# Small attention: fp32 turned probabilities and fp32 products in place of fp16 parts

## The edit

The turned probabilities are one fp32 tile with four slots. It is filled by one copy of a bank, by ScalarE for even units and by VectorE for odd ones. VectorE no longer subtracts. The values are one fp32 tile of 33 columns a head, written by ScalarE alone. Each head's product for a unit is four fp32 matmuls (128x128 weights, 33 columns) in place of twelve fp16 ones. The helper `products` issues the three fp16 products at lines 509 to 511.

```diff
@@ -807,26 +807,41 @@
     GROUP = 2
 
     def __init__(self, m, S, PT, O, ident, scores, values, out):
-        super().__init__(m, S, PT, None, ident, scores, values, out, 1.0, lag=3)
-        self.O = O
+        self.S, self.PT, self.O, self.ident = S, PT, O, ident
+        self.scores, self.values, self.out, self.slots = scores, values, out, 4
+        self.prob = m.sb("prob", [P, 2, D])
+        self.turned = m.sb("turned", [P, self.slots, TT, P])
+        self.nmax = m.sb("head_nmax", [P, TT])
         self.rinv = m.sb("group_rinv", [P, 2, self.GROUP * TT])
+        self.scores_ready, self.max_ready, self.exp_done = m.sem("scores_ready"), m.sem("max_ready"), m.sem("exp_done")
+        self.turn_ready, self.pv_ready, self.rinv_ready = m.sem("turn_ready"), m.sem("pv_ready"), m.sem("rinv_ready")
+        self.copied = [m.sem(f"copied_{side}") for side in ("by_act", "by_dve")]
         self.group_out = m.sem("group_out")
 
     def credits(self, pool):
-        super().credits(pool)
-        pool.sem_inc(self.group_out, 2)
+        for s in (self.exp_done, self.turn_ready, self.group_out):
+            pool.sem_inc(s, self.CREDIT)
+        pool.sem_inc(self.pv_ready, self.slots)
+
+    def pe_turn(self, pe, t, u):
+        pe.wait_ge(self.exp_done, u + 1 + self.CREDIT)
+        if u >= 2:
+            pe.wait_ge(self.copied[u % 2], u // 2)
+        for s in range(TT):
+            mm = pe.transpose(self.PT[t % 2][:, s * P:(s + 1) * P], self.prob[:, t % 2, s * P:(s + 1) * P],
+                              self.ident)
+        mm.then_inc(self.turn_ready, 1)
 
     def pe_values(self, pe, h, t, u, groups):
-        self.pe_wait_copy(pe, u, self.CREDIT)
+        pe.wait_ge(self.copied[u % 2], u // 2 + 1)
         if h % self.GROUP == 0 and t == 0:
             pe.wait_ge(self.group_out, groups + h // self.GROUP + 1)
-        slot = self.turned[:, t % self.slots]
         bank, j = (h // self.GROUP) % 2, t * self.GROUP + h % self.GROUP
         for s in range(TT):
             v = self.values(h, s)
-            w = v[0].shape[-1]
-            mm = products(pe, self.O[bank][:, j * w:(j + 1) * w], (slot[:, 0, s, :], slot[:, 1, s, :]), v,
-                          s == 0, s == TT - 1)
+            w = v.shape[-1]
+            mm = pe.matmul(self.O[bank][:, j * w:(j + 1) * w], self.turned[:, t % self.slots, s, :], v,
+                           start=(s == 0), stop=(s == TT - 1))
         mm.then_inc(self.pv_ready, 1)
 
     def act_exp(self, act, t, u):
@@ -835,11 +850,25 @@
         act.activation(self.prob[:, t % 2, :], self.S[t % 2], ACT.Exp, bias=self.nmax[:, t:t + 1])\
            .then_inc(self.exp_done, 1)
 
+    def act_copy(self, act, t, u):
+        if u % 2 == 1:
+            return
+        act.wait_ge(self.turn_ready, u + 1 + self.CREDIT)
+        act.wait_ge(self.pv_ready, u + 1)
+        act.activation(self.turned[:, t % self.slots].rearrange("p s q -> p (s q)"), self.PT[0], ACT.Copy)\
+           .then_inc(self.copied[0], 1)
+
+    def dve_max(self, dve, t, u):
+        dve.wait_ge(self.scores_ready, u + 1)
+        dve.tensor_reduce(self.nmax[:, t:t + 1], self.S[t % 2], AX.X, ALU.max, negate=True).then_inc(self.max_ready, 1)
+
     def dve_copy(self, dve, t, u):
-        dve.wait_ge(self.copied_a, u + 1 + self.CREDIT)
-        slot = self.turned[:, t % self.slots]
-        dve.tensor_tensor(slot[:, 1].rearrange("p s q -> p (s q)"), self.PT[t % 2],
-                          slot[:, 0].rearrange("p s q -> p (s q)"), ALU.subtract).then_inc(self.copied_v, 1)
+        if u % 2 == 0:
+            return
+        dve.wait_ge(self.turn_ready, u + 1 + self.CREDIT)
+        dve.wait_ge(self.pv_ready, u + 1)
+        dve.tensor_copy(self.turned[:, t % self.slots].rearrange("p s q -> p (s q)"), self.PT[1])\
+           .then_inc(self.copied[1], 1)
 
     def dve_out(self, dve, h, t, u, groups):
         if h % self.GROUP < self.GROUP - 1 or t < TT - 1:
@@ -887,8 +916,7 @@
         wide = half[1].bitcast(F32)
         raw = wide[:, 0:2 * TT * D].rearrange("p (t j d) -> p t j d", t=TT, j=2)
         yh, yl = flat_parts(given)
-        vh, vl = m.sb("vh", [P, TT, H, DH + 2], F16), m.sb("vl", [P, TT, H, DH + 2], F16)
-        high_v = [vh[:, t, :, 0:DH] for t in range(TT)]
+        v32 = m.sb("v32", [P, TT, H, DH + 1])
         ssq = m.sb("ssq", [P, TT, 2 * H])
         rq = m.sb("rq", [P, TT, 2 * H])
 
@@ -930,14 +958,14 @@
         y_added = m.sem("y_added")
         x_added = m.sem("x_added")
         bank_free = m.sem("bank_free")
-        vh_ready, vl_ready = m.sem("vh_ready"), m.sem("vl_ready")
+        v_ready = m.sem("v_ready")
 
         hs = GroupedHeads(
             m, S=[bank[0][:], bank[1][:]], PT=[bank[2][:], bank[3][:]], O=[bank[4][:], bank[5][:]],
             ident=const["ident"][:],
             scores=lambda pe, s, h, t: pe.matmul(s, qT[:, h % 2, t * P:(t + 1) * P], kT[:, h % 2, :], start=True,
                                                  stop=True),
-            values=lambda h, s: (vh[:, s, h, 0:DH + 1], vl[:, s, h, 0:DH + 1]),
+            values=lambda h, s: v32[:, s, h, :],
             out=lambda g: O[:, g // 2, :].rearrange("p (t h d) -> p t h d", t=TT, h=4)[:, :, at(2 * (g % 2), 2), :])
         GROUPS = H // hs.GROUP
         qkv_bank = bank[4:6]
@@ -959,8 +987,7 @@
         @block.gpsimd
         def _(pool):
             hs.credits(pool)
-            pool.memset(vh[:, :, :, DH:DH + 2], 1.0).then_inc(sums_ready, 1)
-            pool.memset(vl[:, :, :, DH:DH + 2], 0.0).then_inc(sums_ready, 1)
+            pool.memset(v32[:, :, :, DH:DH + 1], 1.0).then_inc(sums_ready, 1)
             for j in range(len(split.pieces)):
                 if j == len(split.pieces) // 2:
 
@@ -997,8 +1024,8 @@
 
                 pe.wait_ge(lo4_again, (b + 1) * TT * 2)
                 turn_qk(0)
-                pe.wait_ge(sums_ready, 2)
-                pe.wait_ge(vl_ready, (b + 1) * TT)
+                pe.wait_ge(sums_ready, 1)
+                pe.wait_ge(v_ready, (b + 1) * TT)
 
                 def current(h, t, u):
                     if t == 0:
@@ -1055,7 +1082,7 @@
                 for n, (t, j) in enumerate(projections):
                     act.wait_ge(qkv_ready, b * 12 + n + 1)
                     if j == V_J:
-                        act.activation(high_v[t], by_head(out_of[n]), ACT.Copy, scale=XS * UNSCALE).then_inc(vh_ready, 1)
+                        act.activation(v32[:, t, :, 0:DH], by_head(out_of[n]), ACT.Copy, scale=XS * UNSCALE).then_inc(v_ready, 1)
                     else:
                         act.activation(raw[:, t, j, :], out_of[n][:], ACT.Copy, scale=UNSCALE).then_inc(bank_free, 1)
                         act.wait_ge(bank_free, b * first_v + n + 3)
@@ -1106,11 +1133,6 @@
             dve.wait_ge(gg_ready, 2)
 
             def batch(b, more):
-                def low_values(t):
-                    dve.wait_ge(vh_ready, b * TT + t + 1)
-                    dve.scalar_tensor_tensor(out=vl[:, t, :, 0:DH], in0=by_head(out_of[first_v + t]),
-                                             scalar=XS * UNSCALE, in1=high_v[t], op0=ALU.mult, op1=ALU.subtract).then_inc(vl_ready, 1)
-
                 for t in range(TT):
                     dve.wait_ge(square_ready, (b * TT + t + 1) * QK)
                     dve.tensor_reduce(ssq[:, t, :], tmp[:].rearrange("p a (h d) -> p (a h) d", d=DH), AX.X, ALU.add)\
@@ -1136,9 +1158,6 @@
                         slot = 2 if j == 0 else 1
                         dve.tensor_tensor(dst[:, t, :, slot, :], src, dst[:, t, :, 0, :], ALU.subtract)\
                            .then_inc(lo4_done, 1)
-
-                for t in range(TT):
-                    low_values(t)
 
                 def copy_k(h):
                     dve.wait_ge(qk_turned, b * H + h + 1)
```

## What the kernel has to compute

```python
xn = _rms_norm(x, g_norm) * (1.0 + scale) + shift
q, k, v = split_heads(xn @ W_qkv)          # 16 heads of 32
q, k = _rms_norm(q, g_q), _rms_norm(k, g_k)
attn = softmax(einsum('bhqd,bhkd->bhqk', q, k) * d ** -0.5)
o = einsum('bhqk,bhkd->bhqd', attn, v)
return o + o @ W_out
```

## Where the time went without the edit

| what | before |
|---|---|
| time, median of 3 runs | 1981.23 us (1976.17 to 1982.29) |
| profiled execution: its time, and the span of its slowest core | 1976.49 us, 1974.8 us |
| granted TensorE clock, mean of the cores | 0.982 to 0.988 |
| 210 to 300 us (inside the small attention): TensorE busy | 76.77 of 90 us |
| the same stretch: VectorE busy | 85.34 of 90 us |
| the same stretch: ScalarE busy | 77.58 of 90 us |
| the same stretch: granted TensorE clock | 0.99 |
| 46 to 52 us (top-k phase, only TensorE at work for the most part): granted clock | 1.00 |
| 210 to 300 us: TensorE's weight loads of the turns wait for the exponential | 27.8 us, 53 times |

### Its profile

One profiled execution on the slowest core, in us unless ns is written; L12 is line 12 of the kernel. 1 busy time (PEld: TensorE's weight loads), 2 busy tenths in 40 slices (PEclk: granted clock), 3 DMA queues, 4 the chain that ended last, 5 costly groups with the idle time before them and its releaser, 6 DMA issues. The chain is left out here.

```text
span 1974.8 us, 125425 instructions; the slowest of 8 cores (1959.5 to 1974.8 us)
## 1 busy us (share of the span) xinstructions
PE 1817.1 (92%) x52978; PEld 1558.3 (79%) x52978; DVE 1280.8 (65%) x8351; ACT 1086.4 (55%) x6529; POOL 128.2 (6%) x90
## 2 busy tenths in 40 slices
PE   3857788899999999999999999999999999798988
PEld 3223564799999999999999999999999999445655
DVE  4566893477777777777777777776666666535752
ACT  2225883566666666666666666665555555223532
POOL 1226900000000000000000000000000000300001
PEclk9999899999999999999999999999999999898999
DMA  6202200111111112221122121114200000113211
GB/s 203 81 0 69 62 2 1 34 54 54 45 53 54 54 43 54 54 54 44 54 54 52 46 54 54 54 44 130 73 1 1 1 1 1 45 43 117 75 43 54
DMA packets 62383, 99.21 MB, mean 50 GB/s; under 512 B 6131, under 2 KB 38899, under 8 KB 61686
## 3 DMA queue, kind: packets, MB, share of 16 engines
q1 hardware_dynamic: 62198, 97.39, 17.2%
HBM read 71.68 MB, written 25.69 MB: 49 GB/s over the span
## 5 line engine op out<-in xcount | busy, mean ns | idle before, releaser
L1433 PE MATMUL gru_sum_n<-gru_state_parts,w_hh_hi 128*128 128x32 f16 x8192 | 488.3, 176 | 0.0
L1422 PE MATMUL gru_sum_n<-gru_state_parts,w_hh_lo 128*128 128x32 f16 x8192 | 488.3, 176 | 0.0
L1422 PEld LDWEIGHTS gru_sum_n<-gru_state_parts,w_hh_lo 128*128 128x128 f16 x8192 | 348.9, 96 | 0.0
L1433 PEld LDWEIGHTS gru_sum_n<-gru_state_parts,w_hh_hi 128*128 128x128 f16 x8192 | 348.9, 96 | 0.0
L1422 PE MATMUL gru_sum_rb<-gru_state_parts,w_hh_lo 128*128 128x32 f16 x4096 | 264.4, 178 | 18.1 <-DVEq L1566 7.3
L1516 ACT ACTIVATE gru_reset_gate<-gru_r_in 128x2 f32<-128x2 f32 x512 | 106.2, 207 | 284.2 <-DVE gru_r_in L1571 284.2
L1433 PE MATMUL gru_sum_za<-gru_state_parts,w_hh_hi 128*128 128x32 f16 x4096 | 257.4, 176 | 0.7
L1422 PE MATMUL gru_sum_ra<-gru_state_parts,w_hh_lo 128*128 128x32 f16 x4096 | 257.4, 176 | 0.0
L1422 PE MATMUL gru_sum_za<-gru_state_parts,w_hh_lo 128*128 128x32 f16 x4096 | 257.2, 176 | 0.0
L1433 PE MATMUL gru_sum_ra<-gru_state_parts,w_hh_hi 128*128 128x32 f16 x4096 | 257.2, 176 | 0.0
L1422 PE MATMUL gru_sum_zb<-gru_state_parts,w_hh_lo 128*128 128x32 f16 x4096 | 257.1, 176 | 0.0
(11 more groups left out here) (327 smaller groups left out, 4279.8 us busy)
## 6 DMA issues: line engine op xcount, KB each, us to landing
gru_given_w<-in_L_cond_qkv_w SPq DMA_DIRECT2D x48, 256.0 KB, 4.1
w_qk_parts<-gru_parts_w SPq DMA_DIRECT2D x32, 256.0 KB, 2.9
gru_given_w<-in_L_cond_ffn_w SPq DMA_DIRECT2D x32, 256.0 KB, 3.9
w_parts<-gru_parts_w SPq DMA_DIRECT2D x32, 256.0 KB, 3.0
dit_w_qk<-w_qk_parts SPq DMA_DIRECT2D x16, 512.0 KB, 3.6
room<-w_parts SPq DMA_DIRECT2D x2, 4096.0 KB, 16.8
edge_ada_room<-in_L_cond_ada_w SPq DMA_DIRECT2D x4, 1024.0 KB, 12.6
w_v_parts<-gru_parts_w SPq DMA_DIRECT2D x16, 256.0 KB, 3.1
```

The lines of the kernel that those rows point to most:

```text
L1422: mm = pe.matmul(columns[:, j, 0], w_hh[1][:, k, c:c + P], parts[:, par, 0, k, :, LAST].broadcast_to([P, COPIES]), start=opens, stop=False ...
L1433: mm = pe.matmul(columns[:, j, :, 0:COPIES // 2], w_hh[0][:, k, c:c + P], parts[:, par, :, k, :, LAST].broadcast_to([P, 2, COPIES // 2]), ...
```

## Forecast, written ahead of the run

A nearly full VectorE and a loop over two units were taken to bound the small attention; fp32 products make the loop 2.72 + 0.54 = 3.26 us, the unit likeliest 1.69 us, 14 us more: 1995 us, range 1987 to 2005 us.

## Measured

Change in run time: +1.2%.

| what | before | after |
|---|---|---|
| time, median of 6 runs each | 1978.53 us (1976.17 to 1982.29) | 2008.12 us (1984.21 to 2051.31) |
| ratio after to before | | 1.0115 (95% interval 1.0059 to 1.0171) |
| profiled execution: its time | 1976.49 us | 2006.28 us |
| spans of the cores there | 1959.5 to 1974.8 us | 1974.3 to 2004.5 us |
| small attention, first to last turn, cores at full clock (0.98 to 1.00 from 210 to 300 us) | 92 us on all cores | 104.3 to 104.8 us, cores 4 to 7 |

The change made the kernel slower by about 1%. The ratio leaves out two executions after the change, 2025.95 and 2051.31 us, in which the cores of one die were slowed as a whole; in the median they are kept. The stage became longer by two things that the cores of one execution show side by side: its own work, and on some cores a lower clock.

The account below looks back on a forecast made before the run.

Parts of the forecast that it names:

- VectorE and a loop over two units bound the stage before: Small attention: VectorE's two 684 ns passes a unit, and a TensorE, VectorE, ScalarE loop of 2.7 us for two units.
- the relief cannot pay because the products sit in the loop: Small attention: VectorE falls to some 1.2 us a unit, ScalarE by about 0.3 us, but fp32 products lengthen the loop.
- The sum of the loop, 1.63 us a unit: Small attention after the change: 2.72 + 0.54 = 3.26 us for two units, with TensorE's own work about as long.
- A unit of 1.69 us, and 14 us more: Small attention: likeliest unit time after the change, 0.21 us more for each of 64 units.
- The price of an fp32 product: Small attention's products: 0.213 us apart, from (2.91 - 0.35) / 12 in the top-k phase.
- the total of 0.85 us for four: Small attention: four fp32 products a unit cost 0.85 us instead of 0.31 us for twelve fp16 ones.
- The 33 columns are hidden under the loads: Small attention's fp32 products: columns add no time beyond the weight loads; if they do, the kernel takes 2004 us.
- The range of 1987 to 2005 us: Whole kernel: forecast range around 1995 us, with chances faster 0.05, same 0.10, slower 0.85.

## Afterwards

### Why the prediction was right, and where a step was wrong

The main cause is the time of the fp32 products on TensorE. Four of them take 0.82 us a unit where twelve fp16 ones took 0.31 us, and with them TensorE, which had pauses, is busy 90 of 90 us: from first to last turn the small attention grew from 92 to 104.5 us at full clock. On the cores that the profiled execution slowed to a clock of 0.81, the same work took 118.4 us: of the 26.6 us by which core 0's small attention grew, 13 us are the products' at full clock and 13.6 us the lower clock's. Three kernels show the first part. Twenty more fp16 products a unit in the kernel before, with all else as it was, gave 104.4 us and 1.0077 of the time before. The fp32 products alone, with VectorE and ScalarE at their old load, gave 104.5 us and 1.0074. The new copies with four fp16 products a unit gave 82.8 us and 0.9954.

Point by point:

- *VectorE and a loop over two units bound the stage before; the relief cannot pay because the products sit in the loop.* Right in what it says of the relief, the work taken off VectorE and ScalarE: with the fp32 products the small attention took 104.5 us with it and without it. With it and four fp16 products, 0.10 us a unit where the twelve took 0.31 us, the small attention fell by 9 us; how that splits between the two was not measured. The sum of the loop, 1.63 us a unit, was taken as about as long as TensorE's own work, and the two do come out close: TensorE has no pause left, and its waits for the exponential fell from 27.8 to 6.1 us of 90.
- *A unit of 1.69 us, and 14 us more.* Right in size at full clock: 104.8 us over 63 steps is 1.66 us, and the change measured once more, in six of seven executions at full clock, was 1987.8 against 1974.61 us, 13 us. (0.21 us for 64 units is 13.4 us, which the prediction rounds up.)
- *The price of an fp32 product, read as 0.213 us from thirteen matmuls of the top-k phase at a granted clock of 1.00.* This step was wrong twice, and the two errors cancelled. An fp32 matmul leaves two records, so thirteen records were six and a half matmuls, 0.43 us each. And their durations, 333 ns a load and 352 ns a matmul, are those that the kernel with each fp32 product made in two, of 32 columns and of one, showed at a granted clock of 0.50; at 1.00 its loads took 192 ns. The 1.00 of the windows was no reading, since the trace lists no level of the clock for that phase; by these rows it ran at 0.50. At full clock a product of the change costs 0.205 us, half of 0.41 us. So the total of 0.85 us for four came close to the measured 0.82 us by luck.
- *The 33 columns are hidden under the loads.* Right: in the kernel with each product made in two, products of 32 columns and of one cost the same, 0.41 us at a clock of 0.50 and 0.21 us at 1.00.
- *The range of 1987 to 2005 us.* The median of all six runs, 2008.12 us, lies above it; the ratio of 1.0115 on 1978.53 us is 2001 us. That the second lies inside is in part luck, since what carries the time past the 13 us was not in the sum: the clock. In the profiled execution cores 0 to 3 ran the whole small attention at 0.81 and took 118.4 us in place of 104.8 us, and core 0 lost about 7 us more in the gate inputs, the phase behind it, at 0.79. The one run with all cores at a mean of 0.985 or more took 1984.21 us, which is below the range.

What the traces show of the lower clock: 0.81 (0.8125 in the trace's list) is neither 1.2 nor 2.4 GHz but between them, about 1.95 GHz. In the small attention it came while TensorE had no pause, on cores 0 to 3 in one execution and on cores 4 and 5 alone in another. It is not bound to the fp32 products: in the first of these executions cores 4 and 5 ran the small attention at 1.00 and the fp16 gate inputs behind it at 0.81, and in the kernel before all eight cores stood at 0.81 for 15 to 20 us in the fp16 projections. The Trainium skill, "TensorE: Matmul & The Clock Gate", Part 1, section Seeing it yourself, describes a peak-current limiter that takes a whole die to 13/16 of the clock, 1.95 GHz, depending on the data. The value agrees with 0.81; that it takes the whole die does not, since cores 6 and 7 of the same die stayed at 1.00 beside 4 and 5. The recurrent phase of the kernel before, 575 of 580 us busy on all eight cores, ran at 1.00. What brings the lower clock, and why five of the first six executions of the change lost time to a lower clock and only one of the seven later ones did, stays open; so does any part of the data in it.

### What to carry to other kernels

Trading three fp16 products for one fp32 product is a loss where few columns follow each load of weights: three fp16 ones cost 77 ns here, one fp32 205 ns, and work saved on other engines does not count when TensorE closes the loop. When a price is read from another phase, count its records against the program's instructions, see that the trace lists a clock for that phase at all, and compare its durations with rows whose clock is certain, before it goes into a sum. A change that takes TensorE's last pauses away should be timed often and in more than one job, and its own price read from the cores at full clock.

### What the runs showed of the hardware that was not expected

- Eight fp32 matmuls a unit with 32 and 1 columns ran at a clock of 0.50 for nearly the whole small attention, with TensorE busy 90.00 of 90 us; four with 33 columns ran at 1.00 or 0.81. A full row of TensorE in the profile did not keep the clock up: on core 6 it fell from 1.00 to 0.50 at 225 us without a pause of TensorE, and core 0 took 288.5 us from first to last turn.
- Two cores of a die ran at 0.81 through the small attention while the two others of it ran at 1.00 (spans of 2002.3 us on core 5 and 1982.4 us on core 7).
- The same fp32 load of 128x128 weights took 333 ns at a granted clock of 0.50 and 192 ns at 1.00, in one kernel and on one core, and eight products behind such loads 3.27 us and 1.70 us.
- The traces list levels of the clock only from 149 us or later on, and the 1.00 that windows show before that is no measurement.
